# Deeper rings, a mixed start and an earlier last block in a fused linear-attention and expert kernel

**Trace summary.** How to read it: one execution, slowest core, us unless ns; L and a number is a source line. 1 busy time by engine, 2 the same in 40 slices (tenths; PEclk the granted TensorE clock), 3 DMA queues, 4 the chain that set the end, 5 groups by cost and what they waited for, 6 DMA issues and landing times.

```text
span 619.7 us, 11634 instructions
## 1 busy us (share of the span) xinstructions
PE 427.8 (69%) x3037; PEld 299.7 (48%) x3037; DVE 340.9 (55%) x810; ACT 283.5 (46%) x607; POOL 284.4 (46%) x316
## 2 busy tenths in 40 slices
PE   0144456676978879696969779696959788855522
PEld 0133322234656657576657557575647666622211
DVE  4958876665544536373645446362736444536790
ACT  0446543345373544545463645445454736443020
POOL 5313778772154252626253352627253443652730
PEclk9999999968897969697998979796989989867565
DMA  5822112321011111111111101111111110030491
GB/s 166 254 80 66 53 53 82 110 78 49 2 31 32 32 31 35 33 34 28 31 33 36 31 27 40 32 36 31 31 27 36 31 36 23 23 114 0 112 283 46
DMA packets 49852, 35.76 MB, mean 58 GB/s; under 512 B 6729, under 2 KB 45266, under 8 KB 49794
## 3 DMA queue, kind: packets, MB, share of 16 engines
q1 hardware_dynamic: 44834, 24.77, 14.8%
q0 software_dynamic: 4960, 10.27, 5.3%
HBM read 16.87 MB, written 18.14 MB: 56 GB/s over the span
## 4 chain that ended last, share of the span: by engine, by line
PE 33%; issue 24%; POOL 22%; DMA 9%; DVE 6%; SPq 3%; ACT 2%; POOLq 0%; DVEq 0%; ACTq 0%
POOL slots L383 10%; PE y_ps L1038 9%; PE state_ps L971 8%; POOL mixed L397 5%; DMA mixed<-silu,slot 4%; DMA slot<-slots 3%; POOL kv L290 3%; PE h_ps L1028 2%; PE h_ps L1029 2%; PE h_ps L1030 2%; PE turn_ps L1011 2%; POOL k_dec L297 1%; SPq L227 1%; DVE stats L581 1%; PE misc_ps L995 1%
## 5 line engine op out<-in xcount | busy, mean ns | idle before, releaser
L397 POOL DMA_INDIRECT mixed<-silu,slot x91 | 89.4, 982 | 198.0 <-DVE silu L834 186.0
L1038 PE MATMUL y_ps<-w_sb,h_act 128*128 x728 | 116.3, 309 | 22.6 <-ACT h_act L477 22.6
L1038 PEld LDWEIGHTS y_ps<-w_sb,h_act 128*128 128x128 f32 x728 | 101.7, 216 | 25.3 <-issue 24.4
L825 DVE SCALAR_TENSOR_TENSOR mix<-y_ps,slot,ya 128x128 f32<-128x128 f32 x91 | 31.9, 350 | 110.3 <-ACT ya L482 110.3
L477 ACT ACTIVATE h_act<-h_ps 128x512 f32<-128x512 f32 x91 | 54.3, 597 | 82.1 <-PE h_ps L1030 81.9
L971 PE MATMUL state_ps<-kv,tri 128*128 128x512 f32 x128 | 79.4, 706 | 14.2 <-DVE qs L769 12.5
L383 POOL DMA_INDIRECT slots<-row,place_u x64 | 66.1, 1033 | 35.8 <-issue 19.2
L1028 PE MATMUL h_ps<-slot_t,w_hi 128*128 128x128 f16 x364 | 74.8, 233 | 7.8 <-DVE slot_t L818 4.0
L1029 PE MATMUL h_ps<-slot_t,w_hi 128*128 128x128 f16 x364 | 74.3, 231 | 0.0
L1030 PE MATMUL h_ps<-slot_t,w_lo 128*128 128x128 f16 x364 | 74.3, 231 | 0.0
L444 ACT ACTIVATE proj<-misc_ps 128x448 f32<-128x448 f32 x64 | 34.7, 543 | 79.4 <-PE misc_ps L950 77.9
(11 more groups left out here) (223 smaller groups left out, 787.4 us busy)
## 6 DMA issues: line engine op xcount, KB each, us to landing
slot<-slots SPq DMA_DIRECT2D x91, 65.5 KB, 1.8
xs<-in_L_attn_inputs_dram SPq DMA_DIRECT2D x32, 128.0 KB, 2.7
back<-mixed SPq DMA_DIRECT2D x16, 256.0 KB, 3.7
out_dram<-xs SPq DMA_DIRECT2D x32, 128.0 KB, 2.0
slots<-pad SPq DMA_DIRECT2D x55, 65.5 KB, 2.5
mixed<-silu,slot POOLq DMA_INDIRECT x91, 2.3
w_raw<-in_L_ffn_w_dram SPq DMA_DIRECT2D x1, 1024.0 KB, 8.0
w_sb<-in_L_ffn_w_dram SPq DMA_DIRECT2D x2, 512.0 KB, 9.2
```

Of the source, the lines that this page charges most:

```text
L397: pool.indirect_dma_start(mixed[:, :], bass.IndirectOffsetOnAxis(slot[u % RING][:, TOKEN:TOKEN + 1].bitcast(U32), 0), silu[u // 2 % (RING ...
L1038: m = pe.matmul(y_ps[u % 2][:, i * P:(i + 1) * P], h_act[u % 3][:, (2 * i + f) * P:(2 * i + f + 1) * P], w2_sb[f][:, bass.ds(experts[u][i] ...
```

**Old kernel.**

| | us |
|---|---|
| time, median of 3 | 622.5 |
| profiled execution | 622.16 |
| its span | 619.7 |
| PE busy | 427.8 (69%) |
| DVE busy | 340.9 (55%) |
| ACT busy | 283.5 (46%) |
| POOL busy | 284.4 (46%) |
| statistics, norms, first group's routing | 0 to 54 |
| sends to `slots` | 54 to 139 |
| expert units with attention | 143 to 546 |
| last pass | 548 to 611 |

**Task.**

```python
xn = _layernorm(x, axis=-1)
# attention: state = state * exp(log_gate) + k v ; out = q . state, norm per head
s = _L0_attn_ref(xn, ...)            # gate * o @ Wo
# experts: top 2 of 8 by xn @ router_w.T, softmax of the two logits
g = _silu(_L0_ffn_ref(xn, router_w, w1, w2))   # gelu(xn @ w1[e]) @ w2[e], weighted
x = x + s * g
```

**Modification.** The ring of slot buffers grows from 10 to 14 and the result buffers `back` shrink from 6 to 5; the SiLU ring stays at five pairs and now waits for its own buffer's writes. The fill of `pad` moves to VectorE's first instruction; the low halves of the first group of blocks are made between the statistics of later blocks, and the first four turns on TensorE no longer wait for the split weights. The output projection moves from place 6 to a point in place 7, and the copy of its result behind the exponentials. The last block's decay sums and exponentials move from place 5 and 6 of its step to place 1, and the last pass begins three places earlier, with one block per place from the sixth block on.

```diff
--- before.py
+++ after.py
@@ -36,7 +36,8 @@
 WORDS = 131
 PA, PB, TOKEN = 128, 129, 130
-RING = 10
+RING = 14
+SILU = 5
 PADS = NC + RING + 4
 FIRST_STEP = 3
 LENT = 2
@@ -44,7 +45,7 @@
 GROUPS = 4
 GT = NT // GROUPS
 GB = GT // TILES
-BACK = 6
+BACK = 5
 def gla_moe_kernel(nc, x, Wq, Wk, Wg1, Wg2, Wv, Wg, bg, Wo, router_w, w1, w2, out):
@@ -138,7 +139,7 @@
         gate = [sb(f"gate{i}", [P, TILES, P]) for i in range(2)]
         o_n, go = sb("o_n", [P, TILES, P]), sb("go", [P, TILES, P])
         go_t = sb("go_t", [P, TOK])
-        silu = [sb(f"silu{i}", [P, 2, P]) for i in range(RING // 2)]
+        silu = [sb(f"silu{i}", [P, 2, P]) for i in range(SILU)]
         slot_t = [sb(f"slot_t{i}", [P, 2, 2 * P], F16) for i in range(2)]
         h_act = [sb(f"h_act{i}", [P, 512]) for i in range(3)]
         ya = [sb(f"ya{i}", [P, P]) for i in range(2)]
@@ -204,8 +205,10 @@
         def last_pass(step, e):
-            first = 8 * LAST_UNIT_STEP + 16
-            return [b for b in range(blocks) if max(first + b // 2, 8 * (b + 2) + 7) == 8 * step + e]
+            def due(b):
+                first = 8 * LAST_UNIT_STEP + 13
+                return max(first + b // 2 if b < BACK else first + 3 + b - BACK, 8 * (b + 2) + 7)
+            return [b for b in range(blocks) if due(b) == 8 * step + e]
         def last_of_pair(v):
             return min(2 * v + 2, SLOTS)
@@ -395,7 +398,7 @@
             def send_back(u):
                 wait(pool, silu_done, u // 2 + 1)
                 pool.indirect_dma_start(mixed[:, :], bass.IndirectOffsetOnAxis(slot[u % RING][:, TOKEN:TOKEN + 1].bitcast(U32), 0),
-                                        silu[u // 2 % (RING // 2)][:, u % 2, :], None).then_inc(mixed_out[u % RING], 16)
+                                        silu[u // 2 % SILU][:, u % 2, :], None).then_inc(mixed_out[u % RING], 16)
             for k in range(STEPS):
                 for e in range(8):
@@ -516,7 +519,7 @@
                             wait(act, go_turned, m + 1)
                             wait(act, wo_done, m)
                             act.activation(go_t[:, :], misc_ps[0][:, :], ACT.Copy).then_inc(go_t_done, 1)
-                        if e == 6:
+                        if e == 7:
                             wait(act, wo_done, m + 1)
                             wait(act, sent[m], 16 * TILES)
                             act.activation(row[:, TILES * m:TILES * m + TILES, 0:P],
@@ -527,8 +530,12 @@
                         act.activation(gate_t[:, :, :], proj[k % 2][:, :, CO:CO + P], ACT.Tanh, scale=0.5).then_inc(gate_t_done, 1)
                     if k + 1 < blocks and e in PROJ_SLOTS:
                         copy_proj(k + 1, PROJ_SLOTS.index(e))
-                    if e == 6 and k <= blocks:
-                        exponentials(k - 1 if k >= 1 else None, k if k < blocks else None, k + 1 if k + 1 < blocks else None)
+                    if e == 6 and k + 1 < blocks:
+                        exponentials(k - 1 if k >= 1 else None, k, k + 1)
+                    elif e == 1 and k + 1 == blocks:
+                        exponentials(None, k, None)
+                    elif e == 6 and k <= blocks:
+                        exponentials(k - 1, None, None)
             normal(0)
             for b in range(blocks):
@@ -829,29 +836,35 @@
             def silu_of(v):
                 wait(dve, mix_t_done, v + 1)
                 n = last_of_pair(v) - 2 * v
-                for u in range(2 * v, 2 * v + n):
-                    wait(dve, mixed_out[u % RING], 16 * (u // RING))
-                dve.scalar_tensor_tensor(out=silu[v % (RING // 2)][:, 0:n, :], in0=mix_t[v % 2][:, 0:n, :], scalar=1.0,
+                for u in range(2 * v - 2 * SILU, 2 * v - 2 * SILU + n):
+                    if u >= 0:
+                        dve.wait_ge(mixed_out[u % RING], 16 * (u // RING + 1))
+                dve.scalar_tensor_tensor(out=silu[v % SILU][:, 0:n, :], in0=mix_t[v % 2][:, 0:n, :], scalar=1.0,
                                          in1=mix[v % 2][:, 0:n, :], op0=ALU.add, op1=ALU.mult).then_inc(silu_done, 1)
-            for g in range(GROUPS):
-                for b in range(GB * g, GB * g + GB):
-                    stats_of(b)
-                spread(g)
-                if g >= 1:
-                    shift_of(g - 1)
-                    if g == 1:
-                        split_small()
-                    if g == 2:
-                        dve.memset(pad[:, :, :], 0.0).then_inc(pad_made, 1)
-            shift_of(GROUPS - 1)
+            dve.memset(pad[:, :, :], 0.0).then_inc(pad_made, 1)
+            for b in range(GB):
+                stats_of(b)
+            spread(0)
+            split_small()
+            for b in range(GB, blocks):
+                stats_of(b)
+                if b % GB == 0:
+                    shift_of(b // GB - 1)
+                if b % GB == GB - 1:
+                    spread(b // GB)
+                if 9 <= b < 9 + 2 * GB and b % 2 == 1:
+                    low((b - 9) // 2)
             dve.wait_ge(tokens_made, 1)
             dve.tensor_copy(row[:, :, TOKEN:TOKEN + 1].bitcast(I32).rearrange("p t a -> p (t a)"),
                             token[:, :]).then_inc(tokens_kept, 1)
             for g in range(GROUPS):
-                for b in range(GB * g, GB * g + GB):
-                    low(b)
+                if g >= 1:
+                    for b in range(GB * g, GB * g + GB):
+                        low(b)
                 top_two(g)
+                if g == 0:
+                    shift_of(GROUPS - 1)
                 if g == GROUPS - 1:
                     negative_abs(0)
                 places(g)
@@ -975,7 +988,8 @@
                 if b + 1 < blocks:
                     wait(pe, proj_copied, 4 * (b + 1) + 3)
                 else:
-                    wait(pe, go_t_done, b - 1)
+                    wait(pe, go_t_done, b - 2)
+                    wait(pe, e_done, 3 * b)
                 pe.matmul(misc_ps[0][:, 0:TILES * KW], decay_sum[:, :], log_g[:, :, :].rearrange("p t k -> p (t k)"),
                           start=True, stop=True)
                 for s in range(2):
@@ -1039,6 +1053,19 @@
                                       w2_sb[f][:, bass.ds(experts[u][i], P)], start=(f == 0), stop=(f == FH - 1))
                 m.then_inc(down_done, 1)
+            def out_proj(k, m):
+                wait(pe, go_t_done, m + 1)
+                if k + 1 < blocks:
+                    wait(pe, proj_copied, 4 * (k + 1) + 4)
+                elif k <= blocks:
+                    wait(pe, cross_added, k)
+                else:
+                    wait(pe, attn_done, m)
+                for j in range(TILES):
+                    c = slice(j * P, (j + 1) * P)
+                    i = pe.matmul(misc_ps[1][:, c], go_t[:, c], wo[:, :], start=True, stop=True)
+                i.then_inc(wo_done, 1)
+
             def step(k):
                 for e in range(8):
                     if k == FIRST_STEP - 1 and e == 5:
@@ -1050,6 +1077,8 @@
                         turn_slots(u // 2)
                     if units(k, e, 0) is not None:
                         up(units(k, e, 0))
+                    if 2 <= k <= blocks + 1 and e == 7:
+                        out_proj(k, k - 2)
                     if units(k, e, -1) is not None:
                         down(units(k, e, -1))
                     if units(k, e, 1) is not None:
@@ -1067,33 +1096,21 @@
                             if k + 1 < blocks:
                                 wait(pe, proj_copied, 4 * (k + 1) + 1)
                             else:
-                                wait(pe, e_done, 3 * min(k, blocks))
+                                wait(pe, e_done, 3 * blocks)
                             wait(pe, go_t_done, m)
                             for j in range(TILES):
                                 i = pe.transpose(misc_ps[0][:, j * P:(j + 1) * P], go[:, j, :], ident[:, :])
                             i.then_inc(go_turned, 1)
-                        if e == 6:
-                            wait(pe, go_t_done, m + 1)
-                            if k + 1 < blocks:
-                                wait(pe, proj_copied, 4 * (k + 1) + 4)
-                            elif k <= blocks:
-                                wait(pe, cross_added, k)
-                            else:
-                                wait(pe, attn_done, m)
-                            for j in range(TILES):
-                                c = slice(j * P, (j + 1) * P)
-                                i = pe.matmul(misc_ps[1][:, c], go_t[:, c], wo[:, :], start=True, stop=True)
-                            i.then_inc(wo_done, 1)
                     if k + 1 < blocks and e in PROJ_SLOTS:
                         project(k + 1, PROJ_SLOTS.index(e))
-                    if k < blocks and e == 5:
+                    if k < blocks and e == (5 if k + 1 < blocks else 1):
                         decay(k)
-            pe.wait_ge(split_done, 1)
```

(5 more changed lines are left out.)

**Effect.** Run time went down by 12.5%.

The changed kernel takes 545.07 us (median of 4 runs, 543.58 to 546.56) against 622.98 us for the kernel before in the same runs: a ratio of 0.8751, 95% interval 0.8717 to 0.8786, so 12.5% faster. The prediction had 576 us and a range whose lower end was 558.

The account below looks back on a forecast made before the run. TensorE was taken to set the pace while the expert units run, though not full. The terms summed to 44 to 66 us of gain; 46 us was taken, giving 576.0 us, range 558.0 to 598.0.

Parts of the forecast that it names:

- The output projection: Moved half a unit later in each step, it lands in the 2.08 us stop behind the Gelu: 0 to 10 us.
- The ring: Fourteen slot buffers end TensorE's stop once per eight-unit step: 26 us, and 8 to 14 us more from faster matmuls.
- the slow product: TensorE's product behind the slot wait at 464.53: eight matmuls in 1.76 us that took 1.15 us before the stop.
- The clock: In the expert-unit steps, matmuls keep the faster rate once the slot stop vanishes: 8 to 14 us.
- The start: VectorE's fill and first group's low halves move, so routing begins near 37 instead of 43.63 us: 5 to 7 us.
- The end: Last block's decays half a step earlier bring its keys and norm forward about 6 us; final additions start earlier: 5 to 9 us.
- The pessimism on top: Over the whole sum: lower part taken, 46 us, since a step without its stop may meet ScalarE's or VectorE's order next.
- The rival to the slow side: Later output copy and reordered decays stretch each step beyond the ring's gain; with shorter last pass about 630 us; slower 0.03.

**Why the prediction was wrong.**

The prediction said faster, rightly, and missed the size: it had 46 us of gain, 64.5 at its bound, and 78 were measured. The step that failed is its term for moving the output projection, 0 to 10 us, which measured 27 to 28. By its terms:

**What made the kernel faster.** In each step of eight expert units TensorE had two stops close together, of 1.9 and 2.3 us on average: one for ScalarE's Gelu, behind the exponentials and two table loads, and one for a slot buffer to be read. The deep rings remove the second, the later output projection the first, and with both gone the granted clock stays at 1.00 (the 2.4 GHz level) in all unit steps, where it was 0.88 on average, falling to 0.57 over four microseconds at the stops. The deep rings alone made the kernel 40.4 us faster, the moved projection alone 26.8 us, both together 68.4 us of the 78. The start gave 8.5 us more and the end about 3.

**The ring, forecast at 34 to 40 us (26 of stops, 8 to 14 of clock).** Right in size: with the rings alone the kernel took 584.65 us against 625.08. The stops of 25.8 us vanished; 5.2 us of them came back as a longer wait for the Gelu. In 11 steps TensorE's idle time fell by 24.2 us and its busy time by 13.3. Where the clock was lost the prediction had wrong: it laid the slow product to the stop for the slot, but in the step that it read, the clock fell between 460.5 and 461.0 us, behind the Gelu's stop, and TensorE began to wait for the slot only at 461.80. With the deep rings the low clock stayed, since the Gelu's stop did, and only became shorter: 48 us of the 11 steps instead of 92. That the busy time saved, 13.3 us, lies in the forecast of 8 to 14 is in part luck.

**The output projection, counted at 0 to 10 us. This is the step that failed.** The prediction saw the 2.08 us stop, but priced the move as work that fills a part of it, and counted no clock for it. Alone it gave 26.8 us, and on top of the deep rings 28.0 (584.65 to 556.66): there the 11 steps lost 21.8 us, 10.7 of TensorE's idle time and 11.1 of its busy time, as the clock went from 0.93 to 1.00. By the traces it acts twice, and no run parts the two. In the order before, ScalarE's copy of the projection's result stood ahead of the exponentials and had waited 0.97 us for TensorE, so that the exponentials, and the Gelu behind them, began late; and TensorE had no other work while ScalarE was held for 4.2 us (454.60 to 458.82) by them. Moved, the copy no longer holds them up, and the projection's eight matmuls are TensorE's work in that time. The wait for the Gelu fell from 20.5 us to 4.0 in 11 steps. Of the 23.3 us that the profiled span lost with this move alone, 15.3 lie in those 11 steps, 4.1 in the step that follows them (28.2 to 24.1 us), and the rest at the two ends.

**The clock, forecast at 8 to 14 us.** In the changed kernel it was worth 23.8 us of TensorE's busy time in the 11 steps, 2.2 per step. The prediction read one stop and one slow product behind it, and not that the kernel loses its clock for some microseconds with either stop left alone. With the rings alone the clock still fell to 0.59 over four microseconds at the Gelu's stop, with the projection alone to 0.54 at the slot's. So the last part of the clock comes only when both stops are gone: it is down for 48 and 58 us of the 11 steps with one change alone, and for less than 2 with both. The busy time says the same less evenly, with 13.3 and 2.6 us less alone and 24.4 together; why the projection alone saves so little of it stays open. The half rate is read from the starts of the 128-wide fp16 matmuls, 0.055 us apart in the one state (454.05, 454.11, 454.16) and 0.106 in the other (464.80, 464.91, 465.01). The Trainium skill, "TensorE: Matmul & The Clock Gate", section "Wait — 56ns, not 53.3ns?", has 55.6 and 106.7 ns for this, and the trace agrees. The section "HAM oscillation — how this bites in real kernels" of the same page of the Trainium skill describes a loop whose every round waits for a DMA and then starts at the lower rate again. This kernel's steps show it for a wait on a DMA (0.54 with the projection alone), and for a wait on another engine alike: with the rings alone the product behind the wait for ScalarE at 400.83 us took 2.07 us, and the next one, at 404.37, 1.11.

**The start, forecast at 5 to 7 us.** Right in mechanism and a little small: the first group's routing began 8.0 us earlier, and the kernel with rings, projection and start changed took 8.5 us less than the one without the start (556.66 to 548.18). No run parts the fill from the low halves. VectorE was on the chain there, with the 4.64 us fill and four low halves; the fill now ends while the input is still arriving.

**The end, forecast at 5 to 9 us.** Too high: about 3 us, with 548.18 us for the kernel in which only the last block's decays and the last pass are put back, against 545.07. The last block's decayed keys were ready 8 us earlier, but its queries had to wait 6.07 us for the block before to leave their only buffer, and the outer products stood behind them on GpSimd.

**The pessimism on top.** The sum was 44 to 66 us, short of the 78 even at its upper end, and the prediction took 46 since "a step without its stop may meet ScalarE's or VectorE's order next". That was half true of the rings alone, where the Gelu's stop grew by 5.2 us; but it was the very stop that the other part of the change removed. The rival to the slow side, a stretched step, did not come: the step went from 33.9 to 28.6 us.

**What to carry to other kernels.**

When a change removes two stops of one loop, price each with its idle time and add the clock. Read the granted clock in stretches of a few microseconds around each stop, to see behind which one it falls: here it was lost behind the first stop and paid for behind the second, it fell in step after step of each kernel that kept a stop, and it came back in full only when the last stop was gone. When an engine that waits could be doing later work of its own, look also at what its present work holds up elsewhere; the copy of a result that stands ahead of a long run of ScalarE work delays all that follows. And a decay moved ahead is worth only as much as its buffers let it be: follow the move to the first operation that waits for the block before.

**What the runs showed of the hardware.**

One long gap per step went with the loss of the clock. In the kernel with rings alone TensorE stood idle for 2.45 us until 400.83 us, and from 400 to 404 us it was granted 0.59 of its clock. The fall needn't come at once: in the kernel before, the product behind a gap of 2.08 us still took 1.15 us, at the full rate, and the clock fell behind it. In the changed kernel, with gaps of up to 0.9 us several times per step, the granted clock was 1.00 over 315 us.

A change of ScalarE's function table cost 1.28 us here: the load starts at 454.60 and the first exponential at 455.89, and the load back at 457.53 is followed by the Gelu at 458.82. The Trainium skill, "ScalarE: Activation LUTs", section "What ACT_TABLE_LOAD costs", has 1283 ns for the load and another 1380 ns of drain for every switch. The first figure agrees with the trace; the second is not seen in these rows, and the measured 1.28 us decides here: each load starts 0.02 us after the row copy or activation ahead of it ends (454.58, 457.51).
